# A fused two-layer block: the expert MLP of layer 0 computed with its columns as the output's partitions, and the last two batches of layer 1 taken as one pair

## The diff under test

The expert MLP's gate and up products are turned round: a tile of 128 columns of the weights is the stationary operand, and the 256 tokens of two batches are the moving one, so they come out as columns x tokens, in 6 chunks of two tiles (the last has one) for each of four pairs of batches. The result is then already the stationary operand of the down product, and turn_a goes. The share of a group is now a value per token that differs by partition: a new step turn_share transposes it, ScalarE copies it to SBUF, SyncE stores it to DRAM and loads it back broadcast over the partitions of each group, and GpSimd multiplies it into the silu. The middle tile holds columns of both halves of the mask product and gets two mask matmuls, for which m_stack has 128 zero columns. The down products of a pair of batches are summed in one bank and added to x_res by one instruction. Layer 1's units are four pairs. fold has its own places in the list, the bank plan differs, and TIMES is new throughout.

```diff
-PART_TILES = [range(0, 4), range(4, 8), range(8, 11)]
-NPART = len(PART_TILES)
+PAIRS = 6
+NCHUNK = RUNITS * PAIRS
+TOK = RQ * P
+MID = TILES // 2
+MW = GI + P
+NVAL = 3
...
-UNITS = [range(0, 2), range(2, 4), range(4, 6), range(6, 7), range(7, 8)]
+UNITS = [range(0, 2), range(2, 4), range(4, 6), range(6, 8)]
...
+def tiles_of(n):
+
+    first = 2 * (n % PAIRS)
+    return range(first, min(first + 2, TILES))
...
+    "unit2": [311, 314, 318, 332, 340, 347, 351, 353, 357, 361, 368, 371, 379],
+    "unit3": [356, 358, 360, 362, 364, 365, 366, 367, 369, 373, 375, 376, 380],
+    "low0": [305, 328, 329],
+    "low1": [335, 339, 342],
+    "low2": [363, 370, 372],
+    "low3": [374, 377, 378],
...
+            "stat", "norm", "turn_x", "logits", "top", "turn_top", "flat", "turn_share", "soft", "turn_soft"))
...
-        "chunks": one_by_one(("chunk", b, c) for b in range(B) for c in range(NPART)),
-        "turns": one_by_one(("turn_a", b, c) for b in range(B) for c in range(NPART)),
-        "downs": one_by_one(("down", b) for b in range(B)),
+        "gates": one_by_one(("gate", n) for n in range(NCHUNK)),
+        "ups": one_by_one(("up", n) for n in range(NCHUNK)),
+        "highs": one_by_one(("act_hi", n) for n in range(NCHUNK)),
+        "act_lows": one_by_one(("act_lo", n) for n in range(NCHUNK)),
+        "downs": one_by_one(("down", n) for n in range(NCHUNK)),
...
-            for b in batches_of(which, k):
-                wait_drained(eng, ("down", b))
+            wait_drained(eng, ("sum", batches_of(which, k)[-1] // RQ))
...
+            def load_share(n):
+                if n % PAIRS == 0:
+                    sp.wait_ge(share_stored, 16 * (n // PAIRS + 1))
+                if n == 0:
+                    wait_filled(sp, ("turn_down", 5))
+                if n >= NVAL:
+                    sp.wait_ge(shared, n - NVAL + 1)
+                for p0, p1, groups in cuts_of(n):
+                    step = (groups[-1] - groups[0]) * TOK
+                    src = bass.AP(share_rows.tensor, (n // PAIRS * NG + groups[0]) * TOK,
+                                  [[0, p1 - p0], [step, len(groups)], [1, TOK]])
+                    sp.dma_start(share[p0:p1, n % NVAL, 0:len(groups), :], src).then_inc(share_loaded[n % NVAL], 16)
...
+                elif kind == "turn_share":
+                    r = step[1]
+                    wait_drained(pe, ("flat", r), 1)
+                    turn(step, [(scal[:, b, :], P, NG) for b in batches_of("moe", r)])
                 elif kind == "turn_soft":
                     r = step[1]
                     pe.wait_ge(soft_made, r + 1)
                     turn(step, [(soft_parts[:, 2 * (b % Q) + gh].rearrange("p a c -> p (a c)"), P, P)
                                 for gh in range(2) for b in batches_of("moe", r)])
-                elif kind == "chunk":
-                    _, b, c = step
-                    half, q = b // Q, b % Q
-                    if b == 0 and c == 0:
-                        for which in WORDS:
-                            for k in range(NCH):
-                                wait_drained(pe, ("mask_lo", which, k))
-                    claim(pe, ("up", b, c))
-                    claim(pe, ("gate", b, c))
-                    if b % RQ == 0 and c == 0:
-                        wait_drained(pe, ("turn_soft", b // RQ))
-                    rows = slice(q * P, (q + 1) * P)
-                    cols = columns_of_part(c)
-                    w_cols = cols.stop - cols.start
-                    ops = [(xt[half][:, kt, pa, rows], kt, pb) for kt in range(2) for pa, pb in ((0, 0), (0, 1), (1, 0))]
-                    for i, (lhs, kt, part) in enumerate(ops):
-                        for w, name in enumerate(("gate", "up")):
-                            pe.matmul(psum((name, b, c))[:, 0:w_cols], lhs, w_split[:, w, kt, part, cols],
-                                      start=i == 0, stop=False)
-                    for w, name in enumerate(("gate", "up")):
-                        for gh, whole, here in cut(c, GI // 2):
-                            last = pe.matmul(psum((name, b, c))[:, here], soft_t[half][:, gh, rows], m_stack[:, w, whole],
-                                             start=False, stop=here.stop == w_cols)
-                        fill(last, (name, b, c))
-                elif kind == "turn_a":
-                    _, b, c = step
-                    wait_drained(pe, ("up", b, c))
-                    turn(step, [(act[:, r * P:(r + 1) * P], P, P) for r in PART_TILES[c]])
+                elif kind in ("gate", "up"):
+                    n = step[1]
+                    half, cols = columns_of(n // PAIRS)
+                    if n == 0:
+                        for k in range(NCH):
+                            wait_drained(pe, ("mask_lo", kind, k))
+                        pe.wait_ge(m_cleared, 1)
+                    if n % PAIRS == 0:
+                        wait_drained(pe, ("turn_x", n // PAIRS))
+                        wait_drained(pe, ("turn_soft", n // PAIRS))
+                    claim(pe, step)
+                    w = WORDS[kind]
+                    tiles = tiles_of(n)
+                    for i, t in enumerate(tiles):
+                        dst = psum(step)[:, i * TOK:(i + 1) * TOK]
+                        for kt in range(2):
+                            for pa, pb in ((0, 0), (0, 1), (1, 0)):
+                                pe.matmul(dst, w_split[:, w, kt, pb, t * P:(t + 1) * P], xt[half][:, kt, pa, cols],
+                                          start=i + kt + pa + pb == 0, stop=False)
+                        for gh in range(2):
+                            if t != MID and gh != (t > MID):
+                                continue
+                            last = pe.matmul(dst, m_stack[:, w, (t + gh) * P:(t + gh + 1) * P], soft_t[half][:, gh, cols],
+                                             start=False, stop=t == tiles[-1] and (t != MID or gh == 1))
+                    fill(last, step)
                 elif kind == "down":
-                    b = step[1]
-                    if b == 0:
+                    n = step[1]
+                    r, s = divmod(n, PAIRS)
+                    if n == 0:
                         for p in range(6):
                             wait_drained(pe, ("turn_down", p))
-                    claim(pe, step)
-                    for r in range(TILES):
-                        for c in range(NPART):
-                            if r == PART_TILES[c].start:
-                                wait_drained(pe, ("turn_a", b, c))
-                        if b == B - 1:
-                            last = split_product(psum(step)[:, 0:L], lambda part: a_t[:, r, part, :],
-                                                 lambda part: d_split[:, r, part, :], r == 0, r == TILES - 1)
-                            continue
-                        both = d_split[:, r, :, :].rearrange("p a c -> p (a c)")
-                        if r == 0:
-                            pe.matmul(psum(step)[:, 0:2 * L], a_t[:, r, 0, :], both, start=True, stop=False)
-                        last = pe.matmul(psum(step)[:, 0:L], a_t[:, r, 1, :], d_split[:, r, 0, :], start=False, stop=False)
-                        if r:
-                            last = pe.matmul(psum(step)[:, 0:2 * L], a_t[:, r, 0, :], both, start=False, stop=r == TILES - 1)
-                    fill(last, step)
+                    if s == 0:
+                        claim(pe, ("sum", r))
+                    pe.wait_ge(act_lo, n + 1)
+                    for i, t in enumerate(tiles_of(n)):
+                        for k in range(RQ):
+                            here = slice(i * TOK + k * P, i * TOK + (k + 1) * P)
+                            for j, (pa, pb) in enumerate(((0, 0), (0, 1), (1, 0))):
+                                last = pe.matmul(psum(("sum", r))[:, k * L:(k + 1) * L], a_t[:, n % 2, pa, here],
+                                                 d_split[:, t, pb, :], start=t + k + j == 0,
+                                                 stop=t == TILES - 1 and k + j == RQ + 1)
+                    if s == PAIRS - 1:
+                        fill(last, ("sum", r))
+                    else:
+                        last.then_inc(consumed, 1)
...
+                elif kind == "turn_share":
+                    r = step[1]
+                    wait_filled(act_e, step)
+                    if r:
+                        act_e.wait_ge(share_stored, 16 * r)
+                    else:
+                        wait_drained(act_e, ("turn_router",))
+                    drain(copy(share_t[:, :], psum(step)[0:NG, 0:TOK]), step)
+                elif kind == "gate":
+                    n = step[1]
+                    w = TOK * len(tiles_of(n))
+                    wait_filled(act_e, step)
                     if n == 0:
                         wait_filled(act_e, ("turn_down", 5))
+                    if n >= NVAL:
```

(161 more changed lines are left out.)

123 lines of the change are left out of this document (72 added, 51 removed), and 42 rows, old and new, of the table TIMES.

## The computation

```python
x = x + tanh(g_xattn[0]) * L0_xattn(ctx, ctx, layernorm(x), ssm_kernel, D)
x = x + tanh(g_ffn[0])   * L0_ffn(layernorm(x), ...)
x = x + tanh(g_xattn[1]) * L1_xattn(layernorm(x), ctx, mask)
x = x + tanh(g_ffn[1])   * L1_ffn(layernorm(x), w_fc, w_proj)

def L0_ffn(x):                        # x: 1024 tokens x 256, 8 groups of 176 columns = 1408
    scores = softmax(x @ gate_w.T)    # 64 experts
    w_e = top 8 of scores, zero elsewhere
    flat = w_e[:, inv_map]            # tokens x 8 groups x 8
    scalar = flat.sum(-1)             # the share of each group
    soft = softmax(where(flat == 0, -1e9, flat))
    xg = x + einsum('ngi,ghi->ngh', soft, mask_up_w)
    a = silu(xg @ gate_proj) * (xg @ up_proj)          # per group
    return einsum('ng,ngh->nh', scalar, a @ down_proj) # summed over groups

def L1_ffn(x):
    return square(relu(x @ tern(w_fc).T)) @ tern(w_proj).T
```

## The kernel as it stood

| what | value |
|---|---|
| time, median of 3 runs | 229.38 us (229.27 to 229.91) |
| span of the profiled execution | 227.7 us |
| TensorE matmuls busy | 218.1 us, 96%, 1419 instructions |
| TensorE weight loads busy | 199.1 us, 87% |
| VectorE busy | 177.5 us, 78%, 507 instructions |
| ScalarE busy | 112.2 us, 49% |
| GpSimd busy | 77.2 us, 34% |
| granted TensorE clock, mean | 1.000 |
| chain that ended last | TensorE 74%, VectorE 8%, DMA 6% |

### One profiled run, no edit

The page is one execution under the profiler, slowest core; times in us unless marked ns, Lnnn a source line. Parts: engine busy times, 40 slices in busy tenths (PEclk is TensorE's granted clock), DMA queues, the critical chain, the costliest instruction groups (busy, mean ns, idle before and its releaser), DMA issues.

```text
span 227.7 us, 4257 instructions
## 1 busy us (share of the span) xinstructions
PE 218.1 (96%) x1419; PEld 199.1 (87%) x1419; DVE 177.5 (78%) x507; ACT 112.2 (49%) x221; POOL 77.2 (34%) x113
## 2 busy tenths in 40 slices
PE   7997999989999999999999999999999999999895
PEld 7887999977889889889889889889899989999784
DVE  4579899988988989888877796973488547876774
ACT  2412667933254433745444473485652494347342
POOL 2589887476284221010041353100102210401420
PEclk9999999999999999999999999999999999999999
DMA  6499890000000007000000000000000000000011
GB/s 179 141 330 282 254 353 24 3 0 3 0 1 3 0 3 224 6 1 3 0 0 0 3 0 1 4 0 0 0 0 22 27 0 3 0 24 27 0 48 49
DMA packets 14069, 11.48 MB, mean 50 GB/s; under 512 B 2944, under 2 KB 13792, under 8 KB 14048
## 3 DMA queue, kind: packets, MB, share of 16 engines
q1 hardware_dynamic: 11792, 11.03, 15.9%
q10 hardware_dynamic: 2256, 0.18, 0.9%
HBM read 10.14 MB, written 1.07 MB: 49 GB/s over the span
## 4 chain that ended last, share of the span: by engine, by line
PE 74%; DVE 8%; DMA 6%; SPq 4%; issue 4%; POOL 2%; ACT 1%; ACTq 0%; DVEq 0%; POOLq 0%
PE bank L817 27%; PE bank L655 10%; PE bank L847 7%; PE bank L821 5%; PE bank L898 4%; PE bank L882 4%; PE bank L845 4%; DMA inv_i<-in_inv_map 3%; SPq L614 2%; PE bank L648 2%; PE bank L856 2%; PE bank L868 1%; DVE w_split L1110 1%; PE bank L702 1%; DMA lags<-in_kernel_rev 1%
## 5 line engine op out<-in xcount | busy, mean ns | idle before, releaser
L817 PE MATMUL bank<-w_split,xt 128*128 128x512 f32 (+1 forms) x288 | 66.5, 379 | 0.1
L817 PEld LDWEIGHTS bank<-w_split,xt 128*128 128x128 f32 x288 | 51.3, 188 | 7.2 <-issue 0.3
L1363 DVE SCALAR_TENSOR_TENSOR act<-silu,scal,bank 128x176 f32<-128x176 f32 (+2 forms) x80 | 23.8, 356 | 17.0 <-ACT silu L1054 16.9
L1054 ACT ACTIVATE silu<-bank 128x512 f32<-128x512 f32 (+1 forms) x24 | 13.5, 562 | 28.3 <-PE bank L821 28.2
L1524 POOL TENSOR_TENSOR fold<-prod 128x512 f32<-128x512 f32 x16 | 20.7, 1292 | 16.3 <-DVE att L1222 14.8
L847 PE MATMUL bank<-d_split,a_t 128*128 128x512 f32 x70 | 25.0, 397 | 0.0
L907 ACT ACTIVATE a_t<-bank 128x512 fp32r<-128x512 f32 (+1 forms) x24 | 13.4, 560 | 21.1 <-PE bank L655 20.7
L571 POOL TENSOR_TENSOR kv<-ctx_ext 128x640 f32<-128x640 f32 x15 | 19.5, 1318 | 4.3 <-ACT ctx_ext L907 2.3
L845 PE MATMUL bank<-d_split,a_t 128*128 128x256 f32 x77 | 20.5, 281 | 0.0
L1465 POOL TENSOR_SCALAR ve<-mv 128x2 f32<-128x2 f32 (+2 forms) x11 | 3.1, 285 | 47.1 <-DVE mv L1145 47.1
L1110 DVE TENSOR_TENSOR a_t<-bank,a_t 128x512 fp32r<-128x512 f32 (+1 forms) x24 | 15.4, 640 | 1.6 <-ACT a_t L907 1.6
(11 more groups left out here) (170 smaller groups left out, 478.2 us busy)
## 6 DMA issues: line engine op xcount, KB each, us to landing
toe<-lag_rows SPq DMA_DIRECT2D x3, 512.0 KB, 9.2
ring<-in_down_p SPq DMA_DIRECT2D x2, 704.0 KB, 7.8
ctx<-in_ctx_rows SPq DMA_DIRECT2D x2, 512.0 KB, 5.8
ring<-in_gate_p SPq DMA_DIRECT2D x2, 512.0 KB, 6.8
ring<-in_up_p SPq DMA_DIRECT2D x2, 512.0 KB, 6.4
out_x<-x_res SPq DMA_DIRECT2D x3, 256.0 KB, 2.1
tern_w<-in_w_fc SPq DMA_DIRECT2D x1, 640.0 KB, 4.8
tern_w<-in_w_proj SPq DMA_DIRECT2D x1, 640.0 KB, 6.7
```

The lines of the kernel that those rows point to most:

```text
L817: pe.matmul(psum((name, b, c))[:, 0:w_cols], lhs, w_split[:, w, kt, part, cols], start=i == 0, stop=False)
L1054: drain(act_e.activation(silu[:, n % 2, 0:w_cols], psum(("gate", b, c))[:, 0:w_cols], ACT.Silu), ("gate", b, c))
L1363: drain(dve.scalar_tensor_tensor(out=act[:, whole], in0=silu[:, n % 2, here], scalar=scal[:, b, g:g + 1], in1=psum(("up", b, c))[:, here], ...
```

## Measured

New time over old: 1.0158, so slower.

| kernel | median us | lowest to highest | ratio to the kernel before, 95% interval |
|---|---|---|---|
| before | 229.32 | 229.10 to 229.91 | |
| changed | 232.95 | 231.72 to 234.92 | 1.0158 (1.0095 to 1.0221) |

The four runs of the changed kernel lie in two places. Two took 231.72 and 231.75 us (span 229.8 us) with a mean granted TensorE clock of 1.000; two took 234.16 and 234.92 us with 0.978 and 0.963. The profiled one is that of 234.16 us, span 232.2 us. Both places lie above the kernel before, whose slowest run took 229.91 us.

What follows compares the result with a forecast made beforehand. TensorE was taken to set the pace from the first gate product, near 59 us, to the end. Its work (-9 us), other work fitting into the end (-1) and the longer last chain (+5) summed to -5 us: 224.5 us, range 220.5 to 228.8.

Steps and rivals of the forecast that it cites:

- 9 us less work of TensorE: From the first gate product on: gate/up, transposes of act, share transposes and hidden products together give -9 us of TensorE.
- 1 us more moved behind the last down: At the end: about 1 us more of other work fits into the longer chain of the last batches, -1 us.
- Transposes: Expert MLP: the 88 transposes of act vanish, 0.11 us each, -9.7 us of TensorE.
- Gate and up with the mask: Expert MLP: 78 matmuls of 256 columns per batch, 9.4 us for 9.1 before; about +2 us over eight batches.
- Down: Expert MLP's last product: same columns, 33 matmuls of 256 columns as batch 7 has already; no change.
- The share's transposes: Expert MLP: eight small transposes of the group share come in, +0.9 us of TensorE.
- The -2 us of the hidden products: The two single units: a 128-column hidden matmul costs as much as a 256-column one; twenty fewer give -2 us.
- the way to the other side: Gate to down, through DRAM and GpSimd: TensorE waiting 0.3 us at each of 24 chunks would give 231.7 us; slower 0.16.
- the chain from the last down to the last residual: End of kernel: two batches now end together, so 21 us instead of one batch's 16 us, +5 us.

## Looking back

### Why the prediction was wrong

The prediction was 224.5 us, 220.5 to 228.8, and faster with 0.77; the median is 232.95 us.

**The main cause.** TensorE's waits grew by more than its work fell. Up to the last down (the last product of the expert MLP) TensorE's busy time fell by 8.5 us, but only 4.1 of that is saved in the MLP; about 5 us is work of layer 1 that moved behind the last down. The waits there rose from 5.3 to 9.0 us, so the last down came only 4.8 us earlier (204.6 for 209.4). Behind it the end grew from 18.3 us to 25.2 us at full clock (27.6 in the profiled run): it took over that work, and both last batches begin layer 1 there, so that their chain leaves TensorE waiting. 4.8 us were gained and 6.9 to 9.3 given back.

**The failed step: the sum counted TensorE's work and took its waits as given.** The prediction set 9 us less work of TensorE, and 1 us more moved behind the last down, equal to 10 us of time; the last down came 4.8 us earlier. Three parts of this:
- The work itself. From one matmul's end to the next, waits left out, added up over the trace, the expert MLP took 112.7 us of TensorE before and 108.6 after, -4.1. Transposes: -9.7, as predicted. Gate and up with the mask: 71.9 to 75.1, +3.2 for the +2 predicted, as the mask pieces of before cost 10.6 us for all batches and not 12. Down: 31.2 to 32.3, +1.2 for no change; about half of it is that a batch's alternating 512 and 256 columns had been a little cheaper than 33 pieces of 256, and the other half went away (31.8) in the run without the share's multiplication. The share's transposes: +1.1 for +0.9. The -2 us of the hidden products belongs behind the last down, where in the profiled run, partly at half clock, they took 3.5 us for 4.4.
- The move. About 5 us of layer 1's matmuls (the whole last product of batches 2 and 3, parts of the hidden product of batches 4 and 5, batch 6's scores) slid behind the last down, not 1 us; that alone is neutral.
- The waits ahead of the last down, +3.7 us, which the sum did not hold. Leaving out the share's loads and GpSimd's multiplication brought the last down to 201.5 us and the time to 229.97 us, level with the kernel before (ratio 0.998 to 1.005): the relay through DRAM and GpSimd is worth 3 us, 1.7 of them waits. The prediction named it as the way to the other side, at 0.3 us a chunk; it was 3.1 / 24 = 0.13 us. The other 2 us of added waits lie nearly all in the first 66 us (7.1 for 5.3) and stayed in that run (7.2); they come with the new order of the start (the longest wait on VectorE there, 1.6 us, is for the router's rows), which no run here isolates.

**What ends last is two batches now: right in kind, too small.** The prediction put the chain from the last down to the last residual at 21 us instead of 16, and so gave back 5 us. It measured 24.6 us in the profiled run (204.6 to 229.2), about 22.2 of them without the fall of the clock. Two runs on the kernel before show the late start by itself. With batch 6's norm, turn and scores moved behind the last down and the end ordered to fit, it took 236.03 us, 6.7 more, and its end took 25.2 us, 6.8 of them at half clock. With the two last batches taken as one pair there, it took 236.84 us. Taking the pair apart again in the changed kernel gave 236.25 us, no less than with the pair, so the common start costs without the pair's wider instructions too. The term was mis-sized because the 16 us of before held batch 7 alone: batch 6's scores had been made ahead of the last down, and its later products filled batch 7's waits.

**The clock.** The prediction reckoned with full clock throughout. In the profiled run it fell to half for 10.2 us at 212.2 us, during a wait of 2.4 us for the softmax. Runs at full clock took 231.7 us and those with the fall 234.2 and 234.9, so the fall cost 2.4 to 3.2 us in half of the runs. Without it the kernel would still have been slower than before.

**What stays open.** With batches 6 and 7 taken one by one in the changed kernel and batch 6 started early again (its layer 1 reading x without the last MLP sum), the time was 233.72 us: the end shrank to 21.8 us, and 5.2 us of work moved in front of the last down. The two costs were not removed together in one run, so whether another order of the turned MLP could beat 229.4 us is not shown.

### What to carry to other kernels

When one engine is busy nine tenths of the time, counting its work is not enough: write its waits down beside it, stretch by stretch, and ask of each change whether it adds waits. Work that is finished for two units at once moves the start of everything behind it. The last unit's chain can then lose what used to fill its waits, so price the stretch behind the last shared step first. Moving filler into such a stretch or out of it was nearly a zero sum here, where the filler is the engine's own work: with batch 6 started early the last down came 5.5 us later and the end was 5.8 us shorter.

### What was not expected of the hardware

Two of the changed kernel's four runs had a mean granted clock below 1.0; in the profiled one it fell at the end. In the kernel before TensorE was busy 14.0 of the last 18.3 us, and its clock stood at 1.0 to the end; with the same instructions and batch 6 late (18.0 of 25.2 us) it fell to 0.5 for 6.8 us. In the changed kernel TensorE was busy 1.6 of the 4 us from 209 us on, and the next 5 us ran at half clock. The other two runs of the changed kernel kept full clock with the same instructions, so these waits alone do not settle whether it falls; what does is not shown here. The Trainium skill (TensorE: Matmul & The Clock Gate, "What's actually happening") says that the throttled state is the default and activity releases it. This trace agrees: the clock fell inside a wait and came back at 222.5 us, while TensorE worked without one.

A VectorE instruction that reads two SBUF operands was held up by a GpSimd product that was already under way. The subtraction that makes the low part of the activation (a_t) took 722 ns in the mean in the changed kernel and 651 ns without GpSimd's multiplication by the share:

```profile
L1456 DVE TENSOR_TENSOR a_t<-val,a_t 128x512 fp32r<-128x512 f32 (+1 forms) x24 | 17.2, 722 | 4.1 <-ACT a_t L992 3.9
L1447 DVE TENSOR_TENSOR a_t<-val,a_t 128x512 fp32r<-128x512 f32 (+1 forms) x24 | 15.5, 651 | 4.2 <-ACT a_t L983 3.9
```

The means hide how. In the changed kernel 19 of the 24 took their usual time (about 0.68 us for 512 columns, 0.42 for 256), and five took longer, each begun while a GpSimd product was running. Of the two pairs below, in the first GpSimd began first: the subtraction of 256 columns took 1.32 us and ended 0.28 us after the product. In the second the subtraction began first and kept its 0.68 us, and GpSimd's product took 1.66 us instead of 1.29:

```profile
168.19 1.30 POOL L1584 TENSOR_TENSOR val<-val,share 128x512 f32<-128x512 f32 x1 [2.73 <-ACT val L1147]
168.45 1.32 DVE L1456 TENSOR_TENSOR a_t<-val,a_t 128x256 fp32r<-128x256 f32 x1 [1.96 <-ACT a_t L992]
...
179.85 0.68 DVE L1456 TENSOR_TENSOR a_t<-val,a_t 128x512 fp32r<-128x512 f32 x1
180.03 1.66 POOL L1584 TENSOR_TENSOR val<-val,share 128x512 f32<-128x512 f32 x1 [0.82 <-ACT val L1147]
```

The Trainium skill (SBUF — State Buffer, "SBUF: two separate sides") says that VectorE and GpSimd lock one pair of ports against each other when a VectorE instruction has two SBUF inputs and GpSimd reads SBUF. These rows agree with that: whichever began second was the one that took longer.
